# A gate-widening table built on GpSimd, and another order of the first loads, in a two-layer MoE, mixer and attention kernel

**Profiler page.** How to read it: one execution, slowest core, us unless ns; L and a number is a source line. 1 busy time by engine, 2 the same in 40 slices (tenths; PEclk the granted TensorE clock), 3 DMA queues, 4 the chain that set the end, 5 groups by cost and what they waited for, 6 DMA issues and landing times. The chain is left out here.

```text
span 242.9 us, 6530 instructions; the slowest of 8 cores (238.2 to 242.9 us)
## 1 busy us (share of the span) xinstructions
PE 226.7 (93%) x2483; PEld 174.4 (72%) x2483; DVE 181.4 (75%) x538; ACT 148.1 (61%) x256; POOL 135.8 (56%) x148
## 2 busy tenths in 40 slices
PE   6688999999999889999999999998889999899994
PEld 2255976888586658789898897663765677789993
DVE  1488876787678888887777787987548975887775
ACT  3366437999777856374755643668511699756561
POOL 2143652597669668479656541534601099964851
PEclk9999999999999999999999999997958999999998
DMA  6997897000000004000000000000000000000000
GB/s 129 262 352 232 204 318 250 0 4 0 4 0 0 3 0 177 0 3 1 3 1 3 0 3 3 0 4 0 3 3 0 3 0 4 3 4 0 24 0 24
DMA packets 7038, 12.28 MB, mean 51 GB/s; under 512 B 2272, under 2 KB 5088, under 8 KB 6496
## 3 DMA queue, kind: packets, MB, share of 16 engines
q1 hardware_dynamic: 6144, 10.48, 13.9%
q10 hardware_dynamic: 864, 1.40, 2.4%
HBM read 11.61 MB, written 0.26 MB: 49 GB/s over the span
## 5 line engine op out<-in xcount | busy, mean ns | idle before, releaser
L697 POOL TENSOR_TENSOR work_mem<-work_mem 128x512 f16<-128x512 f32 (+1 forms) x59 | 66.8, 1143 | 44.5 <-ACT work_mem L856 44.5
L847 ACT ACTIVATE work_mem<-set 128x512 f32<-128x512 f32 (+1 forms) x60 | 34.5, 577 | 27.3 <-PE set L1448 24.8
L856 ACT ACTIVATE work_mem<-work_mem 128x512 f16<-128x512 f32 (+1 forms) x60 | 36.4, 614 | 15.3 <-DVE work_mem L1127 10.9
L1127 DVE TENSOR_TENSOR work_mem<-work_mem,set 128x512 f32<-128x512 f32 (+1 forms) x53 | 35.4, 669 | 9.8 <-ACT work_mem L847 4.6
L762 POOL TENSOR_TENSOR seq_mem<-work_mem,seq_mem 128x1024 f16<-128x1024 f32 x9 | 19.1, 2135 | 13.6 <-ACT seq_mem L937 13.1
L1504 PE MATMUL bO<-w2F1hi,work_mem 128*128 128x128 f16 x248 | 24.0, 219 | 0.1
L665 POOL TENSOR_TENSOR rstd<-vpe,neghalf 128x2 f32<-128x2 f32 x12 | 8.5, 707 | 22.5 <-DVE vpe L1015 22.4
L1146 DVE TENSOR_TENSOR work_mem<-work_mem,set 128x512 f32<-128x512 f32 (+1 forms) x24 | 15.4, 641 | 4.7 <-PE set L1483 3.5
L1188 DVE SCALAR_TENSOR_TENSOR x<-bO,rgate,x 128x128 f32<-128x128 f32 x56 | 16.9, 344 | 2.4 <-PE bO L1504 2.1
L1504 PEld LDWEIGHTS bO<-w2F1hi,work_mem 128*128 128x128 f16 x248 | 17.1, 98 | 1.1 <-DVE x L1188 0.3
L824 ACT ACTIVATE xn<-x,shift,rstd 128x128 f32<-128x128 f32 x24 | 10.5, 485 | 11.3 <-DVE shift L1029 11.3
(11 more groups left out here) (276 smaller groups left out, 596.4 us busy)
## 6 DMA issues: line engine op xcount, KB each, us to landing
conv_mem<-convw_dram SPq DMA_DIRECT2D x1, 2304.0 KB, 14.9
stage_mem<-w1g_dram SPq DMA_DIRECT2D x1, 1152.0 KB, 7.6
stage_mem<-w1u_dram SPq DMA_DIRECT2D x1, 1152.0 KB, 12.3
stage_mem<-w_dram SPq DMA_DIRECT2D x1, 1152.0 KB, 14.6
conv_mem<-spreadm_dram SPq DMA_DIRECT2D x1, 512.0 KB, 4.2
stage_mem<-w1g_dram SPq DMA_DIRECT2D x1, 448.0 KB, 11.3
stage_mem<-w_dram ACTq DMA_DIRECT2D x1, 448.0 KB, 11.9
stage_mem<-w1u_dram SPq DMA_DIRECT2D x1, 448.0 KB, 12.4
```

The lines of the kernel that those rows point to most:

```text
L697: pool.tensor_tensor(ehh[1][:, g % HHDEEP, 0:w], eh[:, g % HDEEP, 0:w], ehh[0][:, g % HHDEEP, 0:w], ALU.subtract)\
L847: act.activation(eact[:, g % 2, 0:st.width], gate_of(g)[:, 0:st.width], func, scale=scale).then_inc(S["e_act_ready"], 1)
L856: act.activation(ehh[0][:, g % HHDEEP, 0:w], eh[:, g % HDEEP, 0:w], ACT.Copy).then_inc(S["e_hhi_ready"], 1)
L1127: return dve.tensor_tensor(dst, act_of(g), up, ALU.mult)
```

**Starting point.**

| what | value |
|---|---|
| time, median of 3 runs | 243.56 us (243.51 to 243.7) |
| span of the profiled execution, slowest core (core 0) | 242.9 us |
| spans of the 8 cores | 238.2 to 242.9 us |
| granted TensorE clock, core 0 / core 3 | 0.976 / 0.999 |
| busy share PE / DVE / ACT / POOL | 93% / 75% / 61% / 56% |
| bytes read from HBM | 11.61 MB |

**Reference program.**

```python
x = x + 0.5 * L0_ffn(layernorm(x))      # x: 16 x 256 x 128, float32
x = x + L0_attn(layernorm(x))           # a state-space mixer
x = x + 0.5 * L0_ffn(layernorm(x))
x = x + 0.5 * L1_ffn(layernorm(x))      # 8 routed experts and a shared one, width 256
x = x + L1_attn(layernorm(x))           # 16 heads of 8
x = x + 0.5 * L1_ffn(layernorm(x))

def L0_ffn(x):                          # E = 16 experts, K = 2, width 88
    probs = softmax(x @ Wg.T)
    topw, topi = top_k(probs, 2)
    topw = topw / topw.sum(-1)
    gates = (one_hot(topi, 16) * topw[..., None]).sum(1)
    for e in range(16):
        h = silu(x @ W1[e]) * (x @ W3[e])
        out = out + gates[:, e:e+1] * (h @ W2[e])
    return out
```

**Modification.** The host no longer passes the 128 x 1408 table `sel0`. It passes a 128 x 16 pattern `selp`, loaded with `experts` and `identb`, and GpSimd copies it with every column repeated 88 times into `sel`. The first loads change places: `ident`, `wr0` and the first chunk of `w2` go from SyncE's queue to ScalarE's, the first chunk of `w1u` goes from ScalarE's to SyncE's, and the second half of `x` moves ahead of the weights. The order table and the counts of the filler matmuls move to the head of the file; their values are the same (`pad` had been written as 87.39 + 1.0), and `sel` is added at 10.0.

```diff
+    "sel": [10.0],
-        sel = sb("sel", [P, TILES["F0"] * P], BF16)
+        sel, selp = sb("sel", [P, TILES["F0"] * P], BF16), sb("selp", [P, E0], BF16)
-        ROUTER = [("experts", experts), ("identb", identb)]
+        ROUTER = [("selp", selp), ("experts", experts), ("identb", identb)]
...
         @block.sync
             sp.dma_start(x[:, 0:ST, :], x_dram[:, 0]).then_inc(x_loaded[0], 16)
-            load(sp, "wr0", wr["F0"], wr0_loaded)
-            load(sp, "ident", ident, ident_loaded)
             sp.dma_start(x[:, ST:2 * ST, :], x_dram[:, 1]).then_inc(x_loaded[1], 16)
+            load_first(sp, "w1u", 0)
             load_first(sp, "w1g", 1)
             load_first(sp, "w1u", 1)
-            load_first(sp, "w2", 0)
             load(sp, "convw", convw, conv_loaded)
...
+            def gates_widened():
+                yield AT["sel"][0]
+                pool.wait_ge(router_loaded, ALL_ROUTER)
+                pool.tensor_copy(sel[:, :].rearrange("p (e i) -> p e i", i=I0), selp[:, :].unsqueeze(2).broadcast_to([P, E0, I0])).then_inc(sel_ready, 1)
...
         @block.scalar
             load_first(act, "w1g", 0)
-            load_first(act, "w1u", 0)
-            load(act, "sel0", sel, sel_loaded)
+            load(act, "ident", ident, ident_loaded)
+            load(act, "wr0", wr["F0"], wr0_loaded)
             for n, dst in ROUTER:
                 load(act, n, dst, router_loaded)
+            load_first(act, "w2", 0)
             load_first(act, "w2", 1)
...
                         if g == 0:
-                            pe.wait_ge(sel_loaded, 16)
+                            pe.wait_ge(sel_ready, 1)
```

More of the change, by code:

```diff
@@ L84 @@
 F1_FIRST = next(g for g, st in enumerate(STEPS) if st.kind == "F1")
+IDLE = {"early": [4, 3, 6, 10], "mid": [12, 4, 3, 1], "late": [2, 2, 3, 3, 5, 4, 3, 4, 2]}
+AT = {
+    "sel": [10.0],    "whi": [5.20, 7.94, 14.33, 15.94, 18.49, 19.17],
+    "wlo": [7.04, 8.82, 15.42, 17.78, 20.00, 24.76],
+    "rhi": [8.48],
+    "rlo": [8.74],
+    "mixhi": [31.68],
+    "mixlo": [34.38],
+    "tap": [29.10, 32.08, 34.08, 36.18],
+    "taphi": [31.32, 34.30, 36.29, 38.85],
+    "taplo": [31.83, 35.98, 38.73, 41.74],
+    "rate": [46.10],
+    "latehi": [40.01, 43.39, 45.71, 50.96, 57.11, 58.90, 60.52, 65.34, 79.35],
+    "latelo": [47.08, 56.07, 63.18, 69.13, 75.11, 76.80, 80.11, 86.16, 104.93],
+    "weights_hi": [36.66],
+    "weights_lo": [37.75],
+    "stats": [4.90, 11.23, 33.38, 60.86, 67.33, 87.86, 98.05, 113.12, 132.44, 159.95, 177.18, 207.37],
+    "rstd": [6.04, 12.36, 35.98, 62.51, 68.46, 88.99, 99.18, 114.57, 133.70, 161.09, 178.31, 208.51],
+    "shift": [6.79, 13.18, 36.74, 63.27, 69.70, 89.75, 99.94, 115.33, 134.46, 162.09, 180.46, 209.26],
+    "xn": [7.16, 13.55, 37.61, 63.64, 70.07, 90.12, 100.31, 115.87, 135.19, 163.60, 180.83, 209.64],
+    "T": [8.60, 14.48, 40.16, 64.57, 71.00, 91.05, 101.24, 118.26, 136.26, 164.61, 181.90, 210.91],
+    "xhi": [9.10, 15.18, 42.06, 65.07, 71.50, 91.55, 101.74, 118.76, 136.76, 165.30, 182.40, 211.41],
+    "xlo": [9.53, 17.04, 42.84, 65.50, 72.60, 91.98, 102.58, 119.19, 137.19, 165.73, 182.83, 211.84],
+    "logits": [10.00, 20.39, 73.06, 92.45, 103.37, 120.49, 189.13, 212.52],
+    "top": [10.39, 22.57, 73.45, 92.84, 104.21, 121.35, 190.76, 213.32],
+    "pow": [11.37, 28.11, 74.44, 93.82, 108.77, 124.94, 193.95, 216.51],
+    "index": [12.23, 27.58, 74.44, 94.02, 106.56, 125.36, 195.89, 215.41],
+    "weights": [13.42, 28.88, 76.61, 95.10, 110.19, 129.32, 197.81, 219.93],
+    "parts": [16.42, 31.02, 78.76, 97.24],
+    "gatesT": [17.87, 36.07, 80.20, 98.83],
[9 rows of a table added]
+    "act": [11.04, 15.45, 20.12, 21.88, 23.51, 26.04, 27.90, 39.52, 41.57, 44.86, 49.09, 54.00, 77.58, 81.21, 83.87, 88.05, 89.59, 90.90, 94.58,
[11 rows of a table added]
+    "hhi": [20.61, 21.35, 22.70, 26.31, 28.39, 29.00, 42.33, 42.86, 48.56, 54.27, 56.58, 58.58, 84.36, 86.12, 87.04, 91.82, 92.56, 94.26, 102.01,
+        103.12, 104.90, 105.87, 108.24, 109.37, 110.31, 112.77, 114.85, 116.77, 119.03, 122.02, 123.02, 125.98, 127.96, 129.94, 131.90, 134.17,
+        137.52, 140.52, 143.47, 150.32, 152.46, 153.27, 187.40, 191.65, 200.52, 201.05, 203.35, 205.65, 207.99, 211.68, 214.71, 216.03, 217.10,
+        219.45, 220.96, 223.95, 224.48, 226.18, 228.10, 230.14],
+    "hlo": [21.29, 22.41, 23.53, 26.99, 29.07, 30.19, 43.01, 48.68, 52.51, 54.95, 57.67, 59.05, 85.04, 89.66, 90.78, 92.50, 94.49, 95.61, 102.69,
+        103.81, 106.53, 107.65, 109.75, 110.87, 111.50, 113.45, 115.53, 117.45, 119.71, 122.70, 123.82, 126.66, 128.64, 130.62, 132.58, 134.85,
+        138.20, 141.20, 144.15, 151.00, 153.14, 154.26, 189.63, 192.83, 202.31, 203.43, 205.23, 206.35, 209.18, 212.36, 215.39, 217.49, 218.61,
+        220.13, 221.64, 224.63, 225.75, 226.87, 228.78, 230.82],
+    "down": [23.50, 24.16, 26.02, 28.44, 31.10, 31.76, 48.58, 56.88, 57.54, 58.20, 58.86, 59.55, 91.67, 93.37, 94.03, 94.69, 95.35, 96.11,
[3 rows of a table added]
+    "fsum": [32.92, 60.39, 97.10, 112.65],
+    "v": {10: 51.02, 11: 54.89, 42: 185.84, 43: 189.41, 44: 191.81, 45: 194.67, 46: 199.66},
+    "gate": {24: 114.73, 25: 116.65, 26: 118.57, 27: 120.82, 28: 122.89, 29: 124.83, 30: 126.92, 31: 128.79, 32: 131.78, 33: 134.05, 34: 135.83,
+        35: 138.06, 36: 141.32, 37: 143.34, 38: 147.71, 39: 154.29, 40: 156.16, 41: 159.29, 42: 192.42, 43: 202.31, 44: 204.67, 45: 206.84,
+        46: 208.39, 47: 210.37, 48: 212.79, 49: 214.88, 50: 218.18, 51: 221.78, 52: 222.80, 53: 224.12, 54: 226.05, 55: 228.08, 56: 228.74,
+        57: 230.06, 58: 231.43, 59: 232.09},
+    "mbias": [39.62, 71.80],
+    "mdt": [43.62, 65.97],
+    "dts": [44.01, 66.36],
+    "mpow": [44.50, 66.84],
+    "mexp": [47.18, 68.54],
+    "dts2": [48.84, 70.07],
+    "mbc": [43.77, 66.12],
+    "bcc": [45.35, 67.65],
+    "bcv": [46.86, 68.33],
+    "mxc": [45.30, 67.43],
+    "xcb": [48.23, 70.41],
+    "xv": [49.18, 71.15],
+    "mcum": [49.90, 71.25],
+    "ed": [50.86, 71.86],
+    "mg": [50.40, 71.75],
+    "gm": [52.37, 72.94],
+    "goff": [52.84, 73.40],
+    "trid": [49.80, 50.87, 70.73, 72.48],
+    "seg": [51.44, 52.30, 73.21, 74.07],
+    "decay": [53.02, 53.51, 74.29, 75.15],
+    "mt": [53.67, 54.28, 75.39, 76.00],
+    "mu2": [53.93, 74.93],
+    "gelu": [54.81, 75.81],
+    "myd": [55.08, 76.74],
+    "xsd": [51.94, 73.55],
+    "myoff": [54.59, 76.25],
+    "hm": [57.11, 78.77],
+    "hstats": [58.97, 81.10],
+    "hrstd": [60.53, 82.66],
+    "hn": [61.86, 83.74],
+    "hnT": [62.64, 84.52],
+    "hnTc": [64.42, 85.64],
+    "my": [65.05, 86.27],
+    "madd": [66.86, 87.39],
+    "bias": [142.32, 204.55],
+    "project": [137.83, 167.56],
+    "values": [157.60, 166.20],
+    "vcopy": [158.52, 168.55],
+    "vlo": [162.34, 173.94],
+    "rope": [139.37, 169.10],
+    "sum": [140.71, 170.44],
+    "qkhi": [141.44, 171.18],
+    "qklo": [142.12, 172.19],
+    "spread0": [140.46, 171.61],
+    "spread1": [142.88, 172.93],
+    "shi": [143.32, 173.37],
+    "slo": [144.86, 174.47],
+    "qcopy": [145.52, 175.13],
+    "kcopy": [145.96, 175.57],
+    "first": [147.22, 148.08, 150.26, 152.66, 152.99, 156.08, 176.83, 177.69, 179.44, 182.72, 183.71, 186.09],
+    "reduce": [148.24, 149.38, 151.40, 153.15, 154.82, 157.07, 178.18, 179.32, 181.46, 183.18, 184.70, 187.19],
+    "second": [154.41, 158.67, 161.30, 161.63, 163.75, 166.64, 184.57, 187.61, 191.59, 192.58, 194.79, 196.97],
+    "exp": [155.40, 159.66, 161.76, 164.38, 166.49, 167.63, 185.56, 188.60, 192.18, 194.51, 196.35, 198.68],
+    "exphi": [157.60, 160.95, 162.68, 165.57, 167.56, 169.69, 186.48, 189.52, 193.10, 195.43, 197.76, 199.60],
+    "plo": [158.67, 162.22, 164.30, 166.64, 168.83, 171.05, 187.55, 190.75, 194.93, 197.01, 199.09, 201.17],
+    "pv": [162.89, 168.87, 169.48, 170.09, 171.00, 172.32, 193.57, 194.18, 197.83, 199.19, 201.80, 202.44],
+    "negate": [150.65, 158.34, 180.71, 188.46],
+    "maxT": [150.85, 159.53, 180.91, 189.28],
+    "maxcopy": [151.97, 160.65, 182.67, 190.44],
+    "norm": [173.14, 203.26],
+    "heads": [174.25, 204.40],
+    "oTa": [174.73, 204.88],
+    "mixed": [175.35, 205.45],
+    "add": [176.71, 206.42],
+    "idle_early": [8.603, 10.148, 12.348, 14.483],
+    "idle_mid": [59.553, 62.643, 67.433, 71.758],
+    "idle_late": [152.998, 157.608, 159.538, 161.638, 164.618, 175.353, 177.698, 179.448, 181.908],
+    "pad": [88.39],
+}
@@ L130, in build @@
         ident_loaded, router_loaded, wr0_loaded = sem("ident_loaded"), sem("router_loaded"), sem("wr0_loaded")
-        sel_loaded = sem("sel_loaded")
+        sel_ready = sem("sel_ready")
         first_loaded = {(n, c): sem(f"{n}_loaded{c}") for n in ("w1g0", "w1u0", "w20") for c in range(2)}
@@ L269, in build @@
         LATE = [(n, c) for n in NAMES for c in CHUNK["F1"]]
-        ROUTER, LATE_ROUTER = [("experts", experts), ("identb", identb)], [("wr1", wr["F1"]), ("rb", rb)]
```

(91 more changed lines are left out.)

**Effect.** Change in run time: +4.2%.

The changed kernel takes 254.22 us (median of 4 runs, 252.79 to 269.89) or 253.91 us (median of 3, 252.79 to 254.54, the time used below); the kernel before took 243.55 us beside it. The ratio is 1.042, 95% interval 1.039 to 1.046: slower by 4.2%, where 0.4% faster was forecast. (Two runs on cores with a lower granted clock, that of 269.89 us and one of 278.93 us in the experiment without the copy, are left out of the times and ratios compared.)

What follows compares the result with a forecast made beforehand. The prediction took the first 20 us to be bound by a chain of small steps starting with a load, not TensorE's throughput. 1.9 less 0.8 gives 1.1 us; 243.56 - 1.1 = 242.5 us, range 241.1 to 243.9 us.

Steps and rivals of the forecast that it cites:

- The start is bound by a chain of small steps: First 20 us: a chain starting with a load, not TensorE's throughput, sets the time; the gain should reach the end.
- lands near 7 us: Load of ident, second on a queue behind 256 KB and without sel's 352 KB beside it: expected landing near 7 us.
- the term of 1.1 us: First transpose's wait after its input: 9.89 - 7.98 = 1.9 us, less 0.8 us for the later w1u.
- The first half of w1u lands a microsecond later: w1u's first half, behind both x loads, may land about a microsecond later; ScalarE converts it before router's weights: 0.8 us.
- GpSimd's copy takes at most some 3.1 us: Added GpSimd copy of 1408 columns, estimated from 1143 ns for 512 columns: at most some 3.1 us.
- The small loads land by 8.5 us: Small loads before GpSimd's copy: if landed by 8.5 us, it ends at 11.6 us, about when GpSimd is needed.
- The rival that it named: identb lands at 11.9 us, copy runs to 15.0, power ends at 15.7: 2.3 us slower, near 245; slower overall: 0.14.
- A shift can also move TensorE's clock dips: TensorE: a shift in timing can move its clock dips, either way; no size given.

**Why the prediction was wrong.**

The main cause: in the new order the long rows of convw, a load of 2304 KB for a later layer, run on SyncE's queue while the small loads of the router (selp, experts, identb: 128 rows each, of 32, 144 and 256 bytes) are still in ScalarE's queue. SyncE issues convw at 3.2 us instead of 4.7 us, and its first row moves at 8.9 us instead of 12.3 us (medians of the cores). In the kernel before, identb's last row had gone by then on 7 of the 8 cores; in the changed kernel it went at 16.1 us. The DMA engines took one packet of each queue in turn, and a packet is a row: 101 packets of 1.67 MB on SyncE's queue went with 101 packets of 0.02 MB on ScalarE's between 11 and 16 us. identb took 14.2 us to land instead of 9.1 us (medians of the cores), and both VectorE's index of the top experts and GpSimd's copy wait for it. The first gates (the routing weights of layer L0, which widen to the experts' columns) were ready 7.8 us later and the last store was issued 7.4 us later. With convw and all behind it held back until the small loads had landed the kernel took 245.38 us, 1.1% above before; with convw in rows of 1536 instead of 18,432 bytes, same place and same bytes, 246.09 us, 1.3% above; the changed kernel took 253.91 us, 4.2% above. Either edit alone takes back most of the loss, so the cause is shown.

Point by point:

- The start is bound by a chain of small steps, and a gain there reaches the end. Right for a delay: 7.8 us lost at the first gates were 7.4 us lost at the last store, and with convw held back 1.2 us were 1.2 us. Not shown for a gain: with the copy alone, in the old order of loads, the gates of the profiled execution were 0.6 us earlier, but over six runs the cores' spans were no shorter than before (mean 240.3 against 240.0 us).
- ident (the identity matrix that the first transpose needs) lands near 7 us, and 1.1 us are won. It landed earlier still, at 4.9 us instead of 8.8 us (medians), but the logits came at 10.56 us against 10.58 us: the term of 1.1 us was zero. It was sized on the slowest core, where the transpose of the normalized input waited until 9.89 us; on the median core it began at 8.77 us. In the changed kernel it began at 8.35 us, and nothing was won by that, for the step behind it, VectorE's low part of the input (`xlo`), then stood behind the low part of w1u with no wait on any core. That chain starts with ScalarE. With two loads more to issue, ScalarE reached its table load at 5.3 us instead of 3.6 us (median; 6.71 instead of 3.62 us on the slowest core, where the issue of the two w2 loads took 2.99 us). With the copy alone, where ident landed nearly as early (6.5 us) and ScalarE's issue was as before, 0.46 us were won at the logits. The prediction looked at what each transfer had ahead of it, and not at the engine that issues it and has work of its own behind the issue.
- The first half of w1u lands a microsecond later and delays ScalarE. It landed 0.8 us later (7.6 against 6.8 us, medians), but its conversion came behind the normalization on ScalarE, as before, on 7 of 8 cores, so the landing set little; what delayed the conversion (8.2 against 7.8 us, medians) was mostly ScalarE's later table load.
- GpSimd's copy takes at most some 3.1 us. It took 1.36 us. In the order of before it ran from 9.53 to 10.89 us on the slowest core, clear of GpSimd's power (the step that raises e to the difference of the logits). With the new order and no copy at all the kernel still took 251.55 us, 3.7% above before. The copy isn't the cause.
- The small loads land by 8.5 us; that identb lands as late as before was held "less likely, as these loads no longer follow sel". This is the step that failed. The reason given counted bytes ahead in the loads' own queue, and there it was right: with the copy alone identb landed in 7.0 us instead of 9.1 us. But the neighbour's queue decides as well, by the size of its packets. The change left five loads in front of convw instead of seven. That is hardly less in bytes, 1408 instead of 1480 KB, but 896 rows instead of 1152, and the prediction never asked what moves up. The rival that it named had half of the mechanism, a late identb holding the copy and the power, with landing at 11.9 us and a cost of 2.3 us; it had no reason for identb to be later than before. Measured were 16.5 to 19.6 us for the start of the copy on the 8 cores, and at the last store three times that cost. With the copy left out the wait cost as much, on VectorE, which needs the same group of loads.
- A shift can also move TensorE's clock dips. It made a new one. On the slowest core, while TensorE had nothing to do for 7.1 us, the granted clock went from 1.00 to 0.5 (2.4 to 1.2 GHz), and the ten filler matmuls ahead of the gates' transpose then took 4.47 us. Of the 7.8 us at the first gates, 1.4 us came after GpSimd had made its parts (6.4 us late).

The Trainium skill, page "DMA: Bandwidth & Descriptors", section "Queues, rings and completion order", says that each DMA engine goes round between the queues it has work for, "at *packet* granularity", with some 9 to 17 descriptors in a typical packet. The trace agrees on the turns, 101 and 101 packets in one stretch and 254 and 252 in another, whatever their sizes. It differs in the unit: here a turn was the record of a single row. Its section "Issuing engines are not separate DMA queues" says that loads issued from several engines run on the same 16 DMA engines and interleave. The trace agrees, and here it cost identb 5.1 us (14.2 against 9.1 us to land).

What stays open: the changed kernel's time is 10.4 us longer (253.91 against 243.55 us), and its last store is 7.4 us later on the median core of the profiled execution, which was the shortest of its three (252.79 us). Part of the rest is the slowest core: its span reached 250.4 to 252.2 us in the three runs, 242.9 us in the profiled run before. The last part is the gap between the time and the longest span, 0.8 us in that run before, 1.8 to 1.9 us in the eleven later ones of the kernel before, and 1.9 to 2.5 us with the copy. What the copy alone is worth comes out as a small loss, 0.4% (interval 0.2 to 0.7%); no trace shows what lies in the gap.

**What to carry to other kernels.**

Before moving a load between queues, write down for each queue not just the bytes ahead but the number of rows ahead and the row size of what will run beside it: while both queues had work, a load of many short rows moved at one row for each row of the other queue. Put the short-row loads that start a chain where the other queue has short rows too, or hold the big load back until they have landed; cutting the big load's rows from 18,432 to 1,536 bytes did nearly as well (246.09 against 245.38 us). And when a load is taken from a queue, ask what moves up in its place, and what the engine that now issues it had to do next.

**What the runs showed of the hardware.**

- Two queues shared the same DMA engines by packets and not by bytes, in stretches in which both had work: 101 to 101 packets with 1.67 to 0.02 MB, 254 to 252 with 0.48 to 0.27 MB, 120 to 121 with 1.86 to 0.04 MB. Short rows, mostly of 144 and 256 bytes, passed at 20 a microsecond beside rows of 18,432 bytes; with rows of 1,536 and 3,584 bytes beside them the queue moved 84 packets a microsecond.
- The issue of a load can hold its engine: with more loads in ScalarE's queue, the last two `dma_start` took 1.3 to 3.0 us together on the 8 cores, where the last one had taken 0.45 to 0.53 us in the kernel before. ScalarE's first table load moved from 3.6 to 5.3 us (medians), on the slowest core from 3.62 to 6.71 us. What it waits for no run shows.
- GpSimd repeated a bf16 pattern of 16 columns to 1408 in 1.36 us, in all four kernels that do it.
- During 7.1 us without work TensorE's granted clock went from 1.00 to 0.5, and its next matmuls ran at 0.5, against 1.00 for the same ones before; it was back at 1.00 in the 30 to 40 us window.
